# Second tile joins at visit 36, attention at one pace, last-round transfers issued by GpSimd

**Trace summary.** One profiled execution on the slowest core, in us unless ns is written; L12 is line 12 of the kernel. 1 busy time (PEld: TensorE's weight loads), 2 busy tenths in 40 slices (PEclk: granted clock), 3 DMA queues, 4 the chain that ended last, 5 costly groups with the idle time before them and its releaser, 6 DMA issues.

```text
span 1102.4 us, 13371 instructions
## 1 busy us (share of the span) xinstructions
PE 923.1 (84%) x3698; PEld 684.4 (62%) x3698; DVE 716.3 (65%) x2686; ACT 583.9 (53%) x1607; POOL 295.9 (27%) x315
## 2 busy tenths in 40 slices
PE   1485989999999999689999999999998989983212
PEld 0254656777777777467777777777776666662212
DVE  4872997886966432159788633396874656769873
ACT  2633695667848323234444444454444677777543
POOL 7777747536440000000000000000000002324874
PEclk9687999999999999989999999999999999997555
DMA  8646988889755325899999965699899999998993
GB/s 260 220 116 170 362 291 296 301 302 331 238 180 170 121 99 165 331 361 421 414 416 385 388 257 166 207 404 364 322 348 344 414 412 408 413 392 351 424 428 143
DMA packets 95166, 334.36 MB, mean 303 GB/s; under 512 B 10746, under 2 KB 53124, under 8 KB 84852
## 3 DMA queue, kind: packets, MB, share of 16 engines
q1 hardware_dynamic: 84724, 302.45, 72.4%
q0 software_dynamic: 9600, 30.73, 9.0%
q10 hardware_dynamic: 768, 0.34, 0.1%
HBM read 332.53 MB, written 0.95 MB: 303 GB/s over the span
## 4 chain that ended last, share of the span: by engine, by line
PE 64%; DMA 16%; DVE 9%; POOL 5%; issue 3%; ACT 1%; SPq 1%; POOLq 0%; ACTq 0%; DVEq 0%
PE acc L1110 51%; PE xp L1068 8%; DMA raw<-in_w 8%; DMA stream<-in_lab 6%; POOL stream L650 4%; DVE room L695 3%; DVE stream L810 2%; DMA second<-h_rows 2%; PE xp L1089 1%; DVE cross L751 1%; DVE cross L754 1%; PE xp L1169 1%; SPq L540 1%; ACT raw L896 1%; PE acc L1125 0%
## 5 line engine op out<-in xcount | busy, mean ns | idle before, releaser
L1110 PE MATMUL acc<-raw,cross 128*128 128x300 f32 (+1 forms) x2840 | 742.2, 421 | 38.7 <-DVE cross L754 20.0
L1110 PEld LDWEIGHTS acc<-raw,cross 128*128 128x128 f32 (+1 forms) x2840 | 541.0, 192 | 226.4 <-DVE cross L754 27.3
L896 ACT ACTIVATE raw<-raw,g 128x300 f32<-128x300 f32 (+1 forms) x882 | 400.1, 532 | 285.5 <-DMA raw<-in_w 280.7
L751 DVE TENSOR_TENSOR cross<-first,second 128x640 f32<-128x640 f32 (+1 forms) x276 | 216.5, 804 | 192.3 <-PE acc L1110 105.9
L661 POOL TENSOR_TENSOR stream<-stream,o 128x300 f32<-128x300 f32 x66 | 57.9, 907 | 654.5 <-DMA stream<-in_lab 649.3
L650 POOL DMA_INDIRECT stream<-in_pair,idx x200 | 202.9, 1014 | 113.7 <-issue 59.4
L810 DVE CUSTOM_DVE_ANT_0 stream<-stream,xp 128x300 f32<-128x300 f32 x494 | 195.0, 462 | 10.1 <-DMA stream<-in_lab 9.8
L695 DVE SCALAR_TENSOR_TENSOR room<-stream,wsc 128x300 f32<-128x300 f32 x400 | 165.9, 472 | 14.8 <-DMA stream<-in_pair,idx 14.8
L1068 PE MATMUL xp<-stream,early 128*128 128x301 f32 x400 | 110.1, 426 | 10.5 <-DVE early L727 10.5
L842 ACT ACTIVATE xp<-stream 128x300 f32<-128x300 f32 x200 | 84.2, 421 | 42.4 <-DMA stream<-in_pair,idx 37.3
L1068 PEld LDWEIGHTS xp<-stream,early 128*128 128x128 f32 x400 | 77.6, 195 | 38.1 <-DVE early L727 12.1
(11 more groups left out here) (84 smaller groups left out, 303.9 us busy)
## 6 DMA issues: line engine op xcount, KB each, us to landing
raw<-in_w SPq DMA_DIRECT2D x194, 750.0 KB, 7.1
stream<-in_lab SPq DMA_DIRECT2D x56, 1500.0 KB, 11.3
early<-in_lab SPq DMA_DIRECT2D x9, 1500.0 KB, 12.6
spare<-in_lab SPq DMA_DIRECT2D x9, 1500.0 KB, 14.2
second<-h_rows SPq DMA_DIRECT2D x44, 256.0 KB
second<-h_rows SPq DMA_DIRECT2D x50, 128.0 KB
raw<-in_lab SPq DMA_DIRECT2D x4, 1500.0 KB, 27.4
stream<-in_pair,idx POOLq DMA_INDIRECT x200, 4.8
```

The costliest lines, as they stand in the source:

```text
L751: ins = dve.tensor_tensor(cross[:, x % CR, 0:n, :], first[:, t, DG * s:DG * s + n, :], other.unsqueeze(1).broadcast_to([P, n, P]), ALU.mult)
L896: act.activation(tile, tile, ACT.Copy, scale=g[0:rows_of(u, k), DG * u + k:DG * u + k + 1])\
L1110: ins = pe.matmul(acc[:, t, 0:E], cross[0:rows, x % CR, k, :], raw[0:rows, v % RAWS, k * E:(k + 1) * E], start=False, stop=x == DONE[t] an ...
```

**Timings so far.**

| what | value |
|---|---|
| median of 3 runs | 1108.24 us (1108.23 to 1108.31) |
| the profiled execution: time, span | 1104.44 us, 1102.4 us |
| TensorE products and sums (PE) busy | 923.1 us (84%) |
| VectorE (DVE) busy | 716.3 us (65%) |
| ScalarE (ACT) busy | 583.9 us (53%) |
| GpSimd (POOL) busy | 295.9 us (27%) |
| moved by DMA | 334.36 MB, mean 303 GB/s |
| w7 loads | 194 of 750 KB (768,000 bytes) |
| chain that ended last | PE 64%, DMA 16%, DVE 9%, POOL 5% |

**Task.**

```python
# embedding rows of 50 features: e is (512, 50, 300)
q1 = _attn_pool(x, mask, w1, b1, w2)          # softmax over the 50 rows, weighted sum
q2 = _attn_pool(x, mask, w3, b3, w4)
h = jnp.concatenate([q1, q2], axis=1) @ w5 + b5
f6 = h @ w6 + b6
g = (v @ v.T)[iu, ju]                         # 44850 pairs i < j of 300
cross = h[:, iu] * h[:, ju] * g
f7 = cross @ w7 + b7                          # w7 is 44850 x 300
out8 = jnp.concatenate([f6, f7], axis=1) @ w8 + b8
z = jnp.einsum('bu,bku->bk', out8, label_embedding)   # labels: 512 x 200 x 300
# then a tower of three dense layers on [z, dense_ctx]
```

**Patch.**

`JOIN` goes from 44 to 36 and `ALONE` from 48 to 40, so that w7 is loaded 186 times; the batches of groups 4 to 7 are placed 9 products apart as those of groups 2 and 3 are, and the weighted sums of a group follow one batch earlier; h and the first factors are written and read a few products sooner; `last_load` moves from SyncE to GpSimd, after its gathers, in the order of the tiles.

```diff
--- before.py
+++ after.py
@@ -54,7 +54,7 @@
 
 
 
-JOIN, ALONE = 44, 48
+JOIN, ALONE = 36, 40
 
 
 def alone(t):
@@ -219,7 +219,7 @@
     m = 0
     for j in range(AHEAD, GROUPS):
         for b in range(NB):
-            size = 9 if j < 2 * AHEAD else 13
+            size = 9
             for n in range(GN):
                 vector(place(m + n * size // GN), "score", j, b * GN + n)
             half, m = m + size // 2, m + size
@@ -231,12 +231,11 @@
                 continue
             if b == 0:
                 maximum(end, j - 1)
-            if b == 1:
-                weighed(end, j - 1, 0)
-            if b in (2, 3):
-                weighed(place(half), j - 1, 2 * b - 3)
-                weighed(end, j - 1, 2 * b - 2)
-            if b == 4:
+            if b in (1, 2):
+                weighed(place(half), j - 1, 2 * b - 2)
+                weighed(end, j - 1, 2 * b - 1)
+            if b == 3:
+                weighed(place(half), j - 1, NB - 1)
                 divided(end, j - 1)
     j = GROUPS - 1
     x = place(m)
@@ -472,6 +471,10 @@
 
         TOPS = 7
 
+        def h_rows_from(row, t, *dims):
+
+            return bass.AP(h_rows.tensor, row * B + t * P, [[step * B, n] for step, n in dims] + [[1, P]])
+
         def last_buffers(n, kind):
 
             ks = [k for k, (a, _) in enumerate(LAST[n]) if a == kind]
@@ -498,10 +501,6 @@
                 if v >= RAWS:
                     sp.wait_ge(s_cf, ENDS[v - RAWS])
                 sp.dma_start(raw[:, v % RAWS, :], a["w7"][VISITS[v][0]]).then_inc(s_raw[v % RAWS], 16)
-
-            def h_rows_from(row, t, *dims):
-
-                return bass.AP(h_rows.tensor, row * B + t * P, [[step * B, n] for step, n in dims] + [[1, P]])
 
             def second_load(f):
 
@@ -526,19 +525,6 @@
                     sp.dma_start(second[0:RIM * ARC, f % SR, 1, 0:P],
                                  h_rows_from(EDGE, lo, (1, RIM), (0, ARC))).then_inc(s_se[f % SR], 16)
 
-            def last_load(t):
-
-                for n in range(len(LAST)):
-                    for kind in range(2):
-                        to, rows, ks = last_buffers(n, kind)
-                        for m, k in enumerate(ks):
-                            step = LAST[n][k][1]
-                            if kind == 0:
-                                src = h_rows_from(LAST_ROW[n] + step, t, (1, RUN), (0, DG))
-                            else:
-                                src = h_rows_from(EDGE + step, t, (1, RIM), (1, ARC))
-                            sp.dma_start(to[:, m, :], src).then_inc(s_last, 16)
-
             for v in range(RAWS):
                 w7_load(v)
 
@@ -591,23 +577,18 @@
 
                 now, earlier = ENDS[v - RAWS], ENDS[v - RAWS - 1] if v > RAWS else 0
                 for t in range(1, BT):
-                    if earlier < later(H_AT[t], 8) <= now:
+                    if earlier < later(H_AT[t], 5) <= now:
                         h_out(t)
-                    if earlier < later(H_AT[t], 12) <= now:
+                    if earlier < later(H_AT[t], 10) <= now:
                         sp.wait_ge(s_hp[t], 16)
                         sp.wait_ge(s_hw[t], 32)
                         first_plain(t, 0)
                         first_plain(t, 1)
                         first_left(t)
-                    if earlier < later(DONE[t - 1], 1) <= now:
-
-                        sp.wait_ge(s_cr, DONE[t - 1] + 1)
-                        last_load(t)
                 if earlier < later(H_AT[BT - 1], 16) <= now:
 
                     sp.wait_ge(s_ws, NB * GROUPS)
                     sp.wait_ge(s_hx, BT)
-                    last_load(0)
                 if now >= later(H_AT[BT - 1], 16) and sent < SBUFS:
                     label_load(sent)
                     sent += 1
@@ -650,6 +631,29 @@
                     pool.indirect_dma_start(stream[:, slot(j, n), 0:E], None, a[f"pair_{n}"],
                                             bass.IndirectOffsetOnAxis(idx[:, j * FP + n:j * FP + n + 1], 0))\
                         .then_inc(s_gat[s], 16)
+
+            def last_load(t):
+
+                if t:
+
+                    pool.wait_ge(s_cr, DONE[t - 1] + 1)
+                pool.wait_ge(s_hp[t], 16)
+                pool.wait_ge(s_hw[t], 32)
+                for n in range(len(LAST)):
+                    for kind in range(2):
+                        to, rows, ks = last_buffers(n, kind)
+                        for m, k in enumerate(ks):
+                            step = LAST[n][k][1]
+                            if kind == 0:
+                                src = h_rows_from(LAST_ROW[n] + step, t, (1, RUN), (0, DG))
+                            else:
+                                src = h_rows_from(EDGE + step, t, (1, RIM), (1, ARC))
+                            pool.dma_start(to[:, m, :], src).then_inc(s_last, 16)
+
+
+            pool.wait_ge(s_ws, NB * GROUPS)
+            for t in range(BT):
+                last_load(t)
 
             for c in range(len(LABEL_X), CHUNKS):
                 t = c // LC
```

**Outcome.** The edit cost 1.0% of the run time.

| | before | changed |
|---|---|---|
| median of 4 runs | 1108.28 us (1108.23 to 1108.91) | 1119.49 us (1118.6 to 1121.95) |
| ratio | | 1.0103, 95% interval 1.0086 to 1.0121 |
| the profiled execution: time, span | 1104.44, 1102.4 us | 1121.95, 1119.9 us |

The change made the kernel 11 us slower.

A forecast was written before the change was run, and what follows sets the result against it. TensorE was taken to bound the kernel nearly everywhere up to 830 us, the DMA engines after that. End -15, stall -12, SyncE's issues -2 and attention +12 summed to -17 us: 1091 us, range 1073 to 1107.

The forecast's parts named there:

- the price of attention at 9 products per batch: Attention of groups 4 to 7, 20 batches: 2.0 or 0.3 us longer each, 40 or 6 us; 12 us added.
- the move of the forty small transfers of the last rounds from SyncE to GpSimd: Issuing of the last rounds' small transfers: SyncE no longer spends time on it, 2 us saved.
- The saving at the end: DMA-bound end: fewer w7 loads and label chunks save 35 us, tile 3 starts alone 20 us later; net -15 us.
- The stall before the end of tile 0: Before tile 0 ends: last_load(0) and eight label chunks come long before, so 12 of 14 us come back.
- a way to 1119 us: Strongest opposite case: all 20 attention batches stay at x78 passes, +40 us against 29 saved; slower had chance 0.16.

**Why the prediction was wrong.**

**The main cause.** The forecast was 1091 us, faster than before; the kernel took 1119.5 us against 1108.3. The main cause is one piece of the new placement of the attention: the reciprocal of a group's softmax sum, put 5 products behind the group's last weights instead of 10. With the reciprocal (and the q and h that hang on it) one batch later and nothing else changed, the kernel took 1098.8 us, 20.7 less. VectorE, which works in order, waits there for TensorE's last weighted sum (7.6 us at 223 us), then does six scores, and begins no `cross` tile (the input of TensorE's next products) for 11 us; TensorE has by then used up its tiles and waits 3.7 us. Five such waits stand between 135 and 385 us, and with each TensorE's granted clock fell to 0.50 for 3.4 to 6.8 us. In that stretch TensorE was idle 25.9 us instead of 7.3, and its passes took about 9 us more by the lower clock. The new placement alone made the kernel before 25 us slower (1133.0 against 1107.6 us); next to the join (tiles sharing the w7 visits from unit 36 on), with the small transfers on SyncE, it costs 6 us net (1110.0 against 1103.8 us), because there it also removes a stall at the end of tile 0.

**The step that failed: the price of attention at 9 products per batch.** The prediction took two windows of the old trace, in which TensorE made 78 and 96 passes instead of 100 while VectorE and ScalarE were near full. It priced the 20 batches at 40 or 6 us by them, and took 12 us, since half of the batches lie where VectorE has less to do. (The second window is at that pace only up to some 175 us, by when 180 passes of cross @ w7, 90 products, had been made.) The stretch lost 28.9 us, from h of tile 0 to h of tile 3 and taken to the same number of products. VectorE was not full in it: 15.1, 22.5 and 17.3 of 25 us from 160 to 235 us. What was read as a matter of work per product was one of order. The windows priced the old order of the attention at the new pace, and the diff changed the order as well: weights and reciprocal came forward, and the distance between the last weights and the reciprocal fell from a batch of 13 products to half a batch of 9 (10 and 5 once it is rounded to whole visits). The prediction also left the clock out: its price per batch was taken at a granted clock of 1.00, and the stretch ran at 0.96. With the reciprocal put later, 9.8 us are left for the pace: near the 12 us. That was a number picked between 6 and 40 for the pace alone, so its closeness is in part luck. The old trace did show the danger: VectorE waited 28.6 us at the reciprocal in five places from 135 to 385 us. TensorE was little the worse: it waited 7.2 us for `cross`, never over 1.9 us at a time. In the place looked at a `cross` tile came right behind the reciprocal.

**The step that was left out: when GpSimd's transfers go out.** The prediction took the move of the forty small transfers of the last rounds from SyncE to GpSimd as 2 us saved. It cost 9.5 us: with them back on SyncE the kernel took 1110.0 us. It is not the issuer but the moment. With GpSimd issuing them ten tiles later the kernel took 1110.1 us. SyncE's order had a use that no line of the code names: the ten came behind the second factors that VectorE needs next. From GpSimd they started when their buffer came free, at the end of each tile, and at the end of tile 2 those factors were used 14.0 us after their issue instead of 8.7, and w7 landed 12.7 us after its issue instead of 7.8. TensorE's wait there ended with w7: it stood idle 6.8 us instead of 1.45, and then made ten passes in 5.21 us instead of 2.69, at the lower clock. The Trainium skill, page "DMA: Bandwidth & Descriptors", section "Queues, rings and completion order", says that each DMA engine takes turns between the queues that have work for it, packet by packet. The longer landing (12.7 us instead of 7.8) agrees with it, but no run here shows the turns themselves.

**What was right.** The saving at the end, from eight w7 loads and five label chunks fewer there: the stage from the end of tile 2 on was to be 35 us shorter and its start 20 us later. It became 30.3 us shorter (260.2 to 229.9 us), 32.2 with the transfers on SyncE (228.2 us). The stall before the end of tile 0: 12 of some 14 us were to come back and 11 of 15 did. That needed the earlier end of the attention and the join together; with the placement alone 12 us of stall stayed, with the join alone 21. And the join gains by itself: 1103.8 us with the attention placed as before but for one group, and 23.0 us between the kernels that differ by it at the new pace (1133.0 and 1110.0 us).

**The sum again, with what was measured:** attention 29 where 12 stood, GpSimd's moment 9.5 where -2 stood, the stall -11, the end -32 + 20 = -12, and -2.5 over tiles 1 and 2 with SyncE issuing: 13 us, against 11 between the medians. With the reciprocal one batch later and the small transfers on SyncE the kernel took 1090.6 us (ratio 0.9836, 0.9819 to 0.9852). That it is close to the forecast of 1091 does not make the forecast right: the diff held both steps. The prediction also named a way to 1119 us, all 20 batches at the pace of the worst window. It hit the time by luck: its reason was a full VectorE, and VectorE was not full.

**What to carry to other kernels.**

Where an engine works in order and runs ahead of its consumer, look at every wait in its list for a result of that same consumer: it costs little while the lead is longer than the wait and the consumer's next input comes right behind it, and the consumer stands still once the lead is gone. Here the standing still then cost half as much again, by the lower clock behind it. When a diff moves such a wait, price the order around it, not the busy shares. And transfers that nobody is in a hurry for can hurt as soon as an idle engine may issue them: give them a moment away from the loads that end the next wait (here w7 and the second factors).

**What the runs showed of the hardware.**

- With each of TensorE's five waits of 3.3 to 3.7 us from 135 to 385 us in the changed kernel the granted clock fell from 1.00 to 0.50, from 1.5 us before to 0.7 us after TensorE started again, and stayed there for 3.4 to 6.8 us. In the kernel before, where no wait for `cross` in the same stretch was over 1.9 us, the clock was 1.00 throughout.
- Ten transfers of 60 to 62.5 KB held GpSimd for 6.9 us from first to last issue (1031 ns each on the page, one begun before the other is over) and SyncE for 11.7 us, at the end of tile 2 with the DMA engines near full; at the end of tile 0 in the kernel before it was 7.9 us. Moved off SyncE they free it for that time, and yet the kernel is slower for it.
- Forty such transfers, 2.5 MB of 328, moved the time by 9.5 us by their moment alone.
- The time to h of tile 0, in which nothing differs, varied from 96.1 to 100.6 us among the profiled executions. Stage times between marks repeated far better: the end of tile 0 to that of tile 2 took 369.1, 368.6 and 368.8 us in the three kernels that join at visit 36, place the attention anew and keep the small transfers off that moment (on SyncE; by GpSimd ten tiles later; on SyncE and with the reciprocal later). Differences of single spans below some 4 us were therefore not read.
